# The second weight's mixing product of the last stage, in two fp16 halves instead of fp32

### What does this kernel compute?

```python
def _L1_ffn_ref(x, W1, W2, W3):
    B, S, D, H = (4, 512, 512, 2048)
    ...
    up_gate = jnp.einsum('bsd,hd->bsh', x, W1)
    up_lin = jnp.einsum('bsd,hd->bsh', x, W3)
    hidden = jax.nn.silu(up_gate) * up_lin
    hidden = fwht(hidden)
    out = jnp.einsum('bsh,dh->bsd', hidden, W2)
    return out
```

### What was edited?

The second weight's tile goes through two more steps before its mixing product. ScalarE writes `mix16[.., 0]`, the fp16 high half of 64 times the raw tile, and VectorE `mix16[.., 1]`, the fp16 rest. The product is then two fp16 products into one bank, with an fp16 copy of the signs (`hada16`, made once on ScalarE, kept in a part of `xt` that isn't used until batch 1). The factor 64 moves from the scale of the reading of the bank to the halving. There are two raw places and two split places in the place of four raw ones; a raw place is free when its rest is made, a split place when its product is done. The orders of the loads change with it.

```diff
-    MIX = WS * float(H) ** -0.5
+    MIX = float(H) ** -0.5
...
-        raw_mix = sb("raw_mix", [P, 4, D])
+        raw_mix = sb("raw_mix", [P, 2, D])
+        mix16 = sb("mix16", [P, 2, 2, D], F16)
...
+        hada16 = xt[:, 1, 0, 0, 0:P]
...
             def mix_of(tiles):
                 for t in tiles:
-                    if t >= LT:
-                        sp.wait_ge(mix_done, t - LT + 1)
-                    sp.dma_start(raw_mix[:, t % 4], w_mix[:, t, :]).then_inc(mix_in[t % 4], 16)
+                    if t >= 2:
+                        sp.wait_ge(raw_lo, t - 1)
+                    sp.dma_start(raw_mix[:, t % 2], w_mix[:, t, :]).then_inc(mix_in[t % 2], 16)
...
             raw_of(0)
-            mix_of(range(LT))
+            mix_of((0, 1))
             raw_of(1)
+            mix_of((2, 3))
             raw_of(2)
-            mix_of((4, 5, 6, 7))
             load(1)
+            mix_of((4, 5))
             raw_of(3)
-            mix_of((8, 9))
+            mix_of((6, 7, 8, 9))
             raw_of(4)
             mix_of((10, 11, 12, 13))
...
# ScalarE
+            def halve(tiles):
+                for t in tiles:
+                    act.wait_ge(mix_in[t % 2], 16 * (t // 2 + 1))
+                    if t >= 2:
+                        act.wait_ge(mix_done, t - 1)
+                    nc.scalar.activation(mix16[:, t % 2, 0], raw_mix[:, t % 2], ACT.Copy, scale=WS).then_inc(raw_hi, 1)
...
+            nc.scalar.activation(hada16, hada, ACT.Copy).then_inc(hada_done, 1)
...
             copy_probT(0, range(LT))
+            halve((0, 1))
             mix((0, 1))
...
+                    if b == 0:
+                        halve(MIX_UP.get(t, ()))
                     tile(t, t % 2, b, b == 0 and t < 2)
                     if b == 0:
                         mix(MIX_UP.get(t, ()))
+                        halve(MIX_DOWN.get(t, ()))
                         mix(MIX_DOWN.get(t, ()))
...
# VectorE
+            def halve(tiles):
+                for t in tiles:
+                    dve.wait_ge(raw_hi, t + 1)
+                    nc.vector.scalar_tensor_tensor(mix16[:, t % 2, 1], raw_mix[:, t % 2], WS, mix16[:, t % 2, 0],
+                                                   ALU.mult, ALU.subtract).then_inc(raw_lo, 1)
...
             probT_lo(0, range(LT))
+            halve((0, 1))
             full(dve, XQ + 3, 0)
...
+                    if b == 0:
+                        halve(MIX_UP.get(t, ()))
                     tile(t, t % 2, b, b == 0 and t < 2)
                     if b == 0:
                         mix(MIX_UP.get(t, ()))
+                        halve(MIX_DOWN.get(t, ()))
                         mix(MIX_DOWN.get(t, ()))
...
# TensorE
             def mix(tiles):
                 for t in tiles:
-                    pe.wait_ge(mix_in[t % 4], 16 * (t // 4 + 1))
+                    if t == 0:
+                        pe.wait_ge(hada_done, 1)
+                    pe.wait_ge(raw_lo, t + 1)
                     if t < 2:
                         pe.wait_ge(x3_done, t + 1)
                     else:
                         pe.wait_ge(mix_lo, t - 1)
-                    nc.tensor.matmul(mix_bank(t)[:], hada, raw_mix[:, t % 4], start=True, stop=True).then_inc(mix_done, 1)
+                    for hl in (0, 1):
+                        mm = nc.tensor.matmul(mix_bank(t)[:], hada16, mix16[:, t % 2, hl], start=(hl == 0), stop=(hl == 1))
+                    mm.then_inc(mix_done, 1)
```

More of the change, by code:

```diff
@@ L1778, in ffn_block @@
         raw_in = [sem("raw_in_even"), sem("raw_in_odd")]
-        mix_in = [sem(f"mix_in{i}") for i in range(4)]
+        mix_in = [sem(f"mix_in{i}") for i in range(2)]
+        raw_hi = sem("raw_hi")
+        raw_lo = sem("raw_lo")
+        hada_done = sem("hada_done")
         mix_done = sem("mix_done")
```

### What does the profiler show before the change?

One profiled execution on the slowest core, in us unless ns is written; L12 is line 12 of the kernel. 1 busy time (PEld: TensorE's weight loads), 2 busy tenths in 40 slices (PEclk: granted clock), 3 DMA queues, 4 the chain that ended last, 5 costly groups with the idle time before them and its releaser, 6 DMA issues. The chain is left out here.

```text
span 1451.9 us, 18653 instructions
## 1 busy us (share of the span) xinstructions
PE 1252.7 (86%) x6433; PEld 686.9 (47%) x6434; DVE 948.0 (65%) x1262; ACT 622.1 (43%) x1040; POOL 572.4 (39%) x380
## 2 busy tenths in 40 slices
PE   7877878788676767898989589999999999999998
PEld 3444445545454433446777344444344444444443
DVE  6898899999999977784665566545533454343222
ACT  5668866876886862434444333421131113110000
POOL 0866985996898707616772230002000200000000
PEclk8895896697558988989999899999999999999999
DMA  6001103003022014367554533211200120000000
GB/s 243 12 16 59 59 15 117 37 22 112 6 116 68 1 44 159 103 211 269 182 179 137 160 129 120 70 44 55 91 0 0 44 88 0 1 1 29 1 0 30
DMA packets 42976, 110.04 MB, mean 76 GB/s; under 512 B 6260, under 2 KB 7284, under 8 KB 41624
## 3 DMA queue, kind: packets, MB, share of 16 engines
q1 hardware_dynamic: 34920, 82.09, 16.1%
q0 software_dynamic: 7984, 27.01, 6.6%
HBM read 80.89 MB, written 28.18 MB: 75 GB/s over the span
## 5 line engine op out<-in xcount | busy, mean ns | idle before, releaser
L326 POOL TENSOR_TENSOR s_drive<-s_du,s_b_all 128x1024 f32<-128x1024 f32 x128 | 304.7, 2398 | 113.2 <-DVE s_state L666 77.5
L666 DVE TENSOR_TENSOR_SCAN s_state<-scan_decay,s_drive 128x1024 f32<-128x1024 f32 x128 | 290.6, 2277 | 7.0 <-PE scan_turned L795 2.4
L795 PE MATMUL scan_turned<-kept_ident,s_state 128*128 128x128 f32 x1024 | 187.4, 333 | 74.1 <-DVE kept_x L678 24.9
L795 PEld LDWEIGHTS scan_turned<-kept_ident,s_state 128*128 128x128 f32 x1024 | 145.8, 172 | 152.8 <-DVE s_state L666 89.9
L2153 DVE SCALAR_TENSOR_TENSOR f_hid<-ffn_u,f_sg 128x512 f32<-128x512 f32 x64 | 44.2, 690 | 223.5 <-PE ffn_u L2302 223.5
L2302 PE MATMUL ffn_g<-f_xt,f_wg 128*128 128x512 f16 x768 | 178.0, 382 | 10.3 <-DVE f_hid L2153 9.1
L2302 PE MATMUL ffn_u<-f_xt,f_wl 128*128 128x512 f16 x768 | 176.2, 379 | 0.0
L2311 PE MATMUL ffn_out<-f_wo,f_h 128*128 128x512 f16 x768 | 175.6, 379 | 0.0
L2010 ACT ACTIVATE f_sg<-ffn_g 128x512 f32<-128x512 f32 x64 | 38.2, 597 | 311.5 <-PE ffn_g L2302 311.5
L1940 POOL TENSOR_TENSOR f_rstd<-f_var_eps,f_half 128x4 f32<-128x4 f32 x7 | 7.2, 1028 | 357.1 <-DVE f_var_eps L2085 357.1
L2302 PEld LDWEIGHTS ffn_g<-f_xt,f_wg 128*128 128x128 f16 x768 | 74.8, 98 | 103.6 <-DVE f_hid L2153 11.7
(11 more groups left out here) (299 smaller groups left out, 1774.9 us busy)
## 6 DMA issues: line engine op xcount, KB each, us to landing
expert_out_scratch<-shared_rest SPq DMA_DIRECT2D x39, 256.0 KB, 2.0
s_b_all<-b_rows_scratch SPq DMA_DIRECT2D x4, 2048.0 KB, 7.7
s_b_all<-b_rows_scratch SPq DMA_DIRECT2D x4, 1536.0 KB, 7.6
shared_raw<-w_down SPq DMA_DIRECT2D x10, 512.0 KB, 6.5
kept_early<-ctx_t SPq DMA_DIRECT2D x8, 512.0 KB, 5.3
shared_rest<-x SPq DMA_DIRECT2D x4, 1024.0 KB, 5.6
xn_scratch<-shared_xn SPq DMA_DIRECT2D x4, 1024.0 KB, 4.9
m_mix<-w_out POOLq DMA_DIRECT2D x8, 512.0 KB, 7.2
```

The source lines that it names most:

```text
L326: nc.gpsimd.tensor_tensor(drive[:, k % RING], du[b % 2][:, 2 * j:2 * j + 2, :], b_all[:, n, :].unsqueeze(1).broadcast_to([P, 2, L]), ALU.m ...
L666: nc.vector.tensor_tensor_scan(dst, by, add, 0.0, ALU.mult, ALU.add).then_inc(scan_done, 1)
L795: mm = nc.tensor.transpose(dst[:, e * P:(e + 1) * P], src(e), ident[:])
```

### How fast was the old version?

| | |
|---|---|
| time, median of 3 runs | 1452.73 us (1449.35 to 1454.4) |
| the profiled execution's own time | 1453.73 us |
| span of its profile | 1451.9 us |
| TensorE busy over the span | 1252.7 us (86%) |
| VectorE busy | 948.0 us (65%) |
| ScalarE busy | 622.1 us (43%) |
| from 850 to 865 us: TensorE, VectorE, ScalarE busy | 13.50, 11.64, 8.82 us |
| from 865 to 880 us | 15.00, 7.18, 4.90 us |
| from 880 to 897 us | 15.60, 12.67, 5.22 us |
| from 897 to 920 us | 22.36, 14.01, 6.76 us |
| granted TensorE clock from 850 to 960 us | 1.00 |

### What happened to the run time?

The kernel needs nearly the same time, 0.2% more.

| | before | after |
|---|---|---|
| time, median of 20 runs | 1452.75 us (1449.18 to 1456.4) | 1455.93 us (1451.38 to 1459.82) |
| ratio, 95% interval | | 1.002 (1.0011 to 1.0029) |
| span of the profile | 1451.9 us | 1454.4 us |
| TensorE, VectorE, ScalarE busy | 1252.7, 948.0, 622.1 us | 1247.4, 957.9, 630.7 us |
| instructions of VectorE, ScalarE | 1262, 1040 | 1278, 1057 |

The change did what it says: TensorE is busy 5.3 us less, VectorE 9.9 us more with 16 instructions more, and ScalarE 8.6 us more with 17 more. The kernel is slower by 0.2%, which is clear of the noise but small.

The account below looks back on a forecast made before the run. TensorE was taken to set the pace around the change, with VectorE's row the longer from tile 2's up product (15.1 against 10.3 us). Saving 6.0 us against new waits of about 6.5 gave 1453 us, range 1448 to 1459.

Parts of the forecast that it names:

- The saving, 0.86 us for each of seven pairs, 6.0 us in all: Mixing products on TensorE in batch 0: four fp16 products replace an fp32 pair, 0.86 us less each, 6.0 us over seven pairs.
- A new wait of nearly 5 us ahead of tile 2's down product: TensorE, tiles 12 and 13: waits for VectorE's halving behind the expert additions, 15.1 us of VectorE against 10.3, nearly 5 us.
- That it is the amount of VectorE's work and not its order: VectorE from the end of tile 2's up product: work summed to 15.1 us against 10.3 for TensorE; order not discussed.
- About 1 us more in each of the three pairs behind a down product: Mixing pairs that follow a down product, three of them: 1 us more each.
- Saving and new waits as good as equal, 6.0 against 6.5 us: Up to the queries: saving 6.0 us, new waits about 6.5, queries starting about when they did; within 0.3%, chance 0.59.
- The way in which it could have been slower, late loads from two raw places, with 1458 us: Mixing tile reloads: 4.5 us from issue to landing, three late pairs at about 1.7 us each, 1458 us; slower, chance 0.24.

### Why was the prediction right?

The forecast was no difference within 0.3%, 1453 us with a range of 1448 to 1459; the kernel took 1455.93 us, 0.2% more than before. The main cause is that the faster mixing product moved its work to VectorE, whose row of work in tiles 2 and 3 keeps TensorE waiting. The measure is the stretch from the first gate product of batch 0 to the first query product of batch 1, in which seven of the eight pairs of mixing products stand: 42.95 us before, 44.17 us after. With VectorE's 16 rest halvings left out (the operations that make the fp16 rest of a raw tile) and the loads that waited for them earlier, it took 40.05 us, and the kernel 1450.01 us, 5.9 us less than the changed kernel. With the loads alone made earlier, by four raw places, the stretch was 44.36 us, so the halvings are the cause and not the loads.

- **The saving, 0.86 us for each of seven pairs, 6.0 us in all.** The size of one was right: an undisturbed pair takes 0.87 us after the change and took 1.72 before. Only one of the seven pairs is undisturbed. With all the changed kernel's products done twice, which brings TensorE's old pace back, the stretch grows by 3.9 us; so much of the 6.0 is really had beside VectorE's new work.
- **A new wait of nearly 5 us ahead of tile 2's down product (the one that adds its share to the output banks), since the rest halvings of tiles 12 and 13 stand behind eight expert additions.** Right in place and cause, a little too long. TensorE waits there for 4.0 us. VectorE's row from the end of tile 2's up products (at 877.56 us) to the start of tile 3's first step (892.25) took 14.7 us, where the forecast counted 15.1; and TensorE starts on the first of the two halves, 0.6 us before the second is done.
- **That it is the amount of VectorE's work and not its order.** The forecast only implied it, by summing the row. With the rest halvings of tiles 12 and 13 moved between the expert additions, the wait moved from that pair to the next, 4.50 us in the place of 3.83, and the stretch stayed: 44.19 us.
- **About 1 us more in each of the three pairs behind a down product.** From the end of the block before to the start of the one behind they took 2.05, 1.59 and 2.10 us, that is 1.2, 0.7 and 1.2 us over 0.87. Right in sum.
- **Saving and new waits as good as equal, 6.0 against 6.5 us.** This is nearer than its terms were. The forecast's own waits add up to nearly 8 us and come to 6.5 only if the wait of 1.41 us that the last pair had before is taken off, a step that it doesn't state. Measured, the seven pairs and the down product behind the long wait took 9.6 us more than the new pace, and 2.4 us of such waiting had been there before: 7.2 us new against 6.0 saved, the 1.2 us of the stretch. Two terms were missing. The clock: behind the wait the granted clock was 0.50, and the pair and the down product there took 1.5 us more. With 16 discarded products put into the wait the clock stayed at 1.00, and 0.8 us of this reached the queries. The load: tile 5's raw data came late, ScalarE waited 2.60 us for it, and the pair 4, 5 took 0.7 us more than the new pace. Against them stood the shorter wait (4.0 for 4.8 us) and the larger waits of before (2.4 for 1.4 us). That these errors nearly cancel is luck.
- **The way in which it could have been slower, late loads from two raw places, with 1458 us.** A late load showed in TensorE's row at one pair, with 0.7 us, and not at three with 1.7 us each. With four raw places the wait of 3.8 us and the stretch (44.36 us) stayed.

The stretch explains 1.2 us, and the medians differ by 3.2 us (interval of the ratio 0.11 to 0.29%, or 1.6 to 4.2 us). In the two profiles another 1.46 us lies behind the first query product, where both kernels run the same instructions, and the starts of TensorE's products say where. At tile 2 of batch 2 the gate product follows a wait of 2.64 us for VectorE in both kernels. Before, it went on at the full clock; after, it took 1194.95 - 1190.84 = 4.11 us at a granted clock of 0.63:

```profile
1190.14 2.76 PE L2302 MATMUL ffn_g<-f_xt,f_wg 128*128 128x512 f16 x12 [2.64 <-DVE f_hid L2153]
1192.74 2.75 PE L2302 MATMUL ffn_u<-f_xt,f_wl 128*128 128x512 f16 x12
```

```profile
1190.84 4.32 PE L2334 MATMUL ffn_g<-f_xt,f_wg 128*128 128x512 f16 x12 [2.64 <-DVE f_hid L2177]
1194.95 2.93 PE L2334 MATMUL ffn_u<-f_xt,f_wl 128*128 128x512 f16 x12
```

(The kernel before first, then after the change.) From this gate product to that of tile 3 it took 9.49 us before and 11.18 after, 1.7 us more, of which the same place in batch 1 gave 0.25 back (there the clock fell in both). Of the eight profiles four have the slow form at tile 2 of batch 2, and the medians of these kernels are 1455.88 to 1459.32 us; four have the fast one, with medians of 1450.01 to 1453.48 us. At the same place of batch 1 only two ran at full clock, the kernel without VectorE's rests and the one with the moved rests, and they took 1.4 to 1.7 us less there. So of what lies between the changed kernel and the one without the rests, the two profiles have 2.4 us from the first up product to tile 4 of batch 0 and 3.4 us behind it, 3.1 of them at these two places; not all of the 5.9 us is VectorE's row. Whether the clock there follows from the change or falls by chance wasn't settled: no run changed that place alone, and there is one profile of each kernel. What is shown is the cost inside the stretch; about 2 us of the 3.2 are open, and the forecast had no term for them.

### What carries over to other kernels?

Splitting a product's operand to use a faster product moves work to the engine that splits, so look whether this engine has a gap at that very place: here a tile saved 0.43 us of TensorE and cost 0.62 us of VectorE's busy time and 0.5 of ScalarE's. Sum the second engine's row from one handover to the next and compare it with the first engine's. Here VectorE's was the longer one (14.7 against 10.2 us), and neither another order of its work nor more raw places shortened the stretch; less work on VectorE did. Ahead of such a change, look for the fixed piece of work (here eight additions, 6 us) that a new dependency will stand behind.

### What did the runs show of the hardware that was not expected?

- The wait of 3.8 us on TensorE cost more than itself: the granted clock was 0.50 in the 1.7 us behind it, and 16 products that are thrown away took 3.6 us of the waiting time and kept it at 1.00. At the end of the stretch 0.8 us of the 1.5 were left.
- Shortening a product seems to lower the clock of a later one: with the first mixing pair at 0.87 us, the gate product of tile 0 took 4.0 to 4.2 us in four of five profiles (granted clock 0.50 to 0.59 in its first 3 us), and 2.6 us in all three with that pair at 1.72 us. Eight profiles don't prove it, and it isn't so each time: the changed kernel's own profile is the fifth.
- The same wait isn't always followed by the same clock: behind a wait of 2.64 us at tile 2 of batch 2 the gate product took 2.60 us at 1.00 in the kernel before and 4.11 us at 0.63 in the changed one. Such a place is worth 1.7 us, more than the stretch changed by, and has to be looked for before a small difference of times is put down to a change.
- Time that TensorE lost ahead of a row of work bound by VectorE and the loads was mostly given back, as two profiles show it: of 1.57 us lost at the first gate product, the next pairs returned 1.16.
